# First-wave weights cast into SBUF and copied to DRAM from there, wd casts placed later, attention steps placed by a three-engine model, last block ended by row tiles

### What is the reference?

```python
# x: (4, 4096, 2048) f32, as 16384 rows; per core 2048 rows
Wr[i, j] = w0[i] * dv0 ** (j - i)   for j >= i, else 0     # dv clipped to 0.9..1
Wc[i, j] = w1[j] * dv1 ** (j - i)   for j >= i, else 0
attn(x) = x @ (Wr + Wc) + bias                 # two decaying running sums along the row
ffn(x)  = sparsify_2to4(silu(x @ w_gate) * (x @ w_up)) @ w_down   # 2048 -> 8192 -> 2048
# sparsify: of each four neighbours the two largest by magnitude stay
x = x + layernorm(attn(layernorm(x)))
x = x + layernorm(ffn(layernorm(x)))
```

### What was edited?

Four things change. (1) Each of the first 24 chunks is cast from DRAM into a wpk buffer, where the first wave uses it, and SyncE's queue copies it from there to guc for the waves after; there are nine buffers for the first nine chunks, six after that, and vT is laid out group by group so that its last part is free for the three extra ones. (2) The 64 casts of wd are issued beside the loads of the later chunks, two for each. (3) The order of the attention steps comes from a model of TensorE, ScalarE and VectorE, with no lead of its own; the variance of every attention row is now taken by ScalarE. (4) In the last block the last two eighths are done row tile by row tile, and the last two y tiles have buffers of their own.

```diff
+NL0 = 4 * K0
 NWP = 6
+NE = 3
+BUF = [n if n < NWP + NE else (n - NWP - NE) % NWP for n in range(NL)]
+PREV = [max([m for m in range(n) if BUF[m] == BUF[n]], default=-1) for n in range(NL)]
-            out += [(i - 1, YY), (i - 1, VV)]      # tile_steps(i): C0 of i stands ahead of them
+# plan(): at every moment the engine that is free first takes the slot's work if it is ready,
+# else the next attention step that is ready by the model
+US = {C0: 2.4, SC0: 4.5, SC1: 4.5, MW: 2.4, MB: 2.4, TT: 2.5, YY: 2.7, F1: 2.6, F2: 3.3,
+      F3: 2.2, R2: 3.4, V1: 3.7, V2: 2.3, CV: 2.0, TR: 1.7}
+CHUNK, SILU, HMUL, MASK, LOAD = 6.93, 0.95, 0.75, 7.0, 6.0
+VEC, SCA, TEN = plan()
...
 # SyncE
+            def keep_w(n):
+                y.wait_ge(d_wg[BUF[n]], landed(n))
+                y.dma_start(out=guc_d[n, :, :],
+                            in_=wpk[BUF[n]][:, :]).then_inc(d_gc[n], 16)
-            for n in range(NWP - 1):
-                load_w(n)
+            for n in range(6):
+                keep_w(n)
             for i in range(3):
                 store_y(i)
                 load_x(i + 4)
+                if i == 0:
+                    for n in range(6, NWP + NE):
+                        keep_w(n)
...
+                    if NWP + NE <= q + 7 < NL0:
+                        keep_w(q + 7)
+                    if NL0 <= q + NWP - 1 < NLW:
+                        load_w(q + NWP - 1)
...
 # GpSimd
-            for i in range(4):
+            for i in range(2):
                 p.wait_ge(d_x[i], 16)
-            for c in range(4 * K0):
-                for q in range(2):
-                    p.dma_start(out=guc_d[c, :, q * HB:(q + 1) * HB],
-                                in_=gu_d[c, :, q * HB:(q + 1) * HB]).then_inc(d_pc[c], 16)
             def load_w(n):
-                p.wait_ge(s_gu, LAST[n - NWP] + 1)
+                if PREV[n] >= 0:
+                    p.wait_ge(s_gu, LAST[PREV[n]] + 1)
+                    if PREV[n] < NL0:
+                        p.wait_ge(d_gc[PREV[n]], 16)
...
+            for m in range(NL0):
+                load_w(m)
             n = 0
-            for u in range(K0, NG * K0 - 1):
-                p.wait_ge(s_gu, 4 * u)
-                for _ in range(2):
-                    cast_wd(n)
-                    n += 1
             for m in range(NLW, NL):
                 load_w(m)
-                if n < 8 * NSC:
-                    cast_wd(n)
-                    n += 1
+                for _ in range(2):
+                    if n < 8 * NSC:
+                        cast_wd(n)
+                        n += 1
...
 # TensorE
-            for i in range(NG):
-                transposes(i)
...
+                    if last and sc >= NSC - 2:
+                        continue
+                if last:
+                    for rt in range(4):
+                        for q in range(2):
+                            down(b, NSC - 2, rt, q)
+                            down(b, NSC - 1, rt, q)
...
 # VectorE: a tile's steps, one after the other: C0, SC0, SC1, MW, MB, TT, then YY
-                elif step == ST and i >= NG:
-                    v.wait_ge(s_att, att(i, 6))
-                    for c in range(4):
-                        bn = v.bn_stats(st6a[i % 2][:, 6 * c:6 * c + 6],
-                                        S1[:, 512 * c:512 * c + 512])
...
-            for i, step in LEAD:
-                attn(i, step)
...
+                    for i, step in VEC[q]:
+                        attn(i, step)
                     v.wait_ge(s_silu, q + 1)
```

More of the change, by code:

```diff
@@ L50 @@
         LAST[load_of(_u, _r)] = 4 * _u + _r
[L53 to L59, removed]
-        out += [(i - 1, YY), (i - 1, VV)]
[L61 to L92, removed]
+BUF = [n if n < NWP + NE else (n - NWP - NE) % NWP for n in range(NL)]
+PREV = [max([m for m in range(n) if BUF[m] == BUF[n]], default=-1) for n in range(NL)]
+def cast_on_way(n):
+    return n < NL0 or n >= NLW
+def landed(n):
+    return (32 if cast_on_way(n) else 16) * sum(
+        BUF[m] == BUF[n] and cast_on_way(m) == cast_on_way(n) for m in range(n + 1))
@@ new lines, with plan, at, ready @@
+C0, SC0, SC1, MW, MB, TT, YY, F1, F2, F3, R2, V1, V2, CV, TR = range(15)
+CHAIN = [C0, SC0, SC1, MW, MB, TT]
+ACTS = [CV, R2, V1, V2, F3, F2, F1]
+US = {C0: 2.4, SC0: 4.5, SC1: 4.5, MW: 2.4, MB: 2.4, TT: 2.5, YY: 2.7, F1: 2.6, F2: 3.3,
+      F3: 2.2, R2: 3.4, V1: 3.7, V2: 2.3, CV: 2.0, TR: 1.7}
+CHUNK, SILU, HMUL, MASK, LOAD = 6.93, 0.95, 0.75, 7.0, 6.0
+def plan():
+    vec, sca, ten = ([[] for _ in range(NSLOT)] for _ in range(3))
+    end, x_in, chunk, silu, hmul = {}, {i: 6.0 + 4.0 * i for i in range(4)}, {}, {}, {}
+    nxt = [0] * 15
+    def at(i, k):
+        return 0.0 if i < 0 else end.get((i, k), 1e9)
+    def ready(i, k):
+        return {F1: max(x_in.get(i, 1e9), at(i - 1, F2)), F2: at(i, F1),
+                F3: max(at(i, F2), at(i - 1, SC1)), R2: at(i, TT), V1: at(i, YY),
+                V2: max(at(i, V1), at(i - 1, TR)), CV: at(i, TR),
+                TR: max(at(i, V2), at(i - 1, CV)),
+                C0: max(at(i, F3), at(i - 1, TT)),
+                SC0: max(at(i, C0), at(i - 1, YY) if i == NG else 0.0),
+                SC1: max(at(i, SC0), at(i - 1, YY)), MW: at(i, SC1), MB: at(i, MW),
+                TT: at(i, MB), YY: at(i, R2)}[k]
+    def give(table, q, i, k, t):
+        end[i, k] = t + US[k]
+        nxt[k] += 1
+        table[q].append((i, k))
+        return end[i, k]
+    tp = ta = tv = 0.0
+    qp = qa = qv = 0
+    while nxt[CV] < NT:
+        t = min(tp, ta, tv)
+        if t == tp:
+            g, sp = UNITS[qp // 4]
+            free = qp < 3 or hmul.get(qp - 3, 1e9) <= t
+            has_v = sp or qp % 4 or at(4 * g + 3, CV) <= t
+            i = nxt[TR]
+            if i < NT and ready(i, TR) + 0.5 <= t and (free or not has_v):
+                tp = give(ten, qp, i, TR, t)
+            elif free and has_v:
+                tp = chunk[qp] = t + CHUNK
+                qp += 1
+            else:
+                tp += 0.1
+        elif t == ta:
+            todo = [k for k in ACTS if nxt[k] < NT and ready(nxt[k], k) + 0.5 <= t]
+            if chunk.get(qa, 1e9) <= t and (qa < 2 or hmul.get(qa - 2, 1e9) <= t):
+                ta = silu[qa] = t + SILU
+                qa += 1
+            elif todo:
+                i, k = nxt[todo[0]], todo[0]
+                ta = give(sca, qa, i, k, t)
+                if k == V2 and i in X_NEXT:
+                    x_in[X_NEXT[i]] = max(ta, at(i, YY) + LOAD) + LOAD
+            else:
+                ta += 0.1
+        else:
+            n = sum(nxt[k] for k in CHAIN)
+            if silu.get(qv, 1e9) <= t:
+                tv = hmul[qv] = t + HMUL
+                qv += 1
+                tv += MASK if qv % 4 == 0 else 0.0
+            elif nxt[YY] < NT and ready(nxt[YY], YY) + 0.2 <= t:
+                tv = give(vec, qv, nxt[YY], YY, t)
+            elif n < 6 * NT and ready(n // 6, CHAIN[n % 6]) + 0.1 <= t:
+                tv = give(vec, qv, n // 6, CHAIN[n % 6], t)
+            else:
+                tv += 0.1
+    return vec, sca, ten
@@ L100 @@
 X_PREV = {i: (i - 4 if i < 7 else i - 3) for i in range(4, NT)}
[L103 to L110, removed]
+X_NEXT = {X_PREV[i]: i for i in X_PREV}
+VEC, SCA, TEN = plan()
+Y_AT = {i: q for q in range(NSLOT) for i, k in VEC[q] if k == YY}
+V_AT = {i: q for q in range(NSLOT) for i, k in SCA[q] if k == V2}
+for _g in range(NG):
+    assert all(any(i == j for _q in range(4 * K0 * _g + 1) for j, _ in TEN[_q])
+               for i in range(4 * _g, 4 * _g + 4)), _g
 NSC = 8
@@ L194, in build_core @@
         vT = AA("vT", KT * R, BF16, R2_)
-        wpk = [AA(f"wpk{i}", KT * 256, BF16, R3 + 8192 * i) for i in range(NWP)]
+        wpk = [AA(f"wpk{i}", KT * 256, BF16,
+                  R3 + 8192 * i if i < NWP else R2_ + 32768 + 8192 * (i - NWP))
+               for i in range(NWP + NE)]
         h = [AA(f"h{i}", 4 * G, BF16, R4 + 4096 * i) for i in range(3)]
@@ L208, in build_core @@
             [R1 + 32768, R2_, R2_ + 16384, R2_ + 32768, R3 + 32768])]
-        yb = [AA(f"yb{i}", D, F32, R2_ + 49152 + 8192 * i) for i in range(2)]
+        yb = [AA(f"yb{i}", D, F32,
+                 R2_ + 49152 + 8192 * i if i < 2 else R3 + 32768 + 8192 * (i - 2))
+              for i in range(4)]
         zb = AA("zb", 4 * D, F32, R4)
@@ L221, in build_core @@
         d_c = sem("d_c")
+        d_eye = sem("d_eye")
         d_cg = sem("d_cg")
@@ L224, in build_core @@
         d_y = [sem(f"d_y{i}") for i in range(4)]
-        d_pc = [sem(f"d_pc{i}") for i in range(4 * K0)]
+        d_gc = [sem(f"d_gc{i}") for i in range(NL0)]
         d_w = [sem(f"d_w{i}") for i in range(NWP)]
-        d_wg = [sem(f"d_wg{i}") for i in range(NWP)]
+        d_wg = [sem(f"d_wg{i}") for i in range(NWP + NE)]
         d_hs = [sem(f"d_hs{i}") for i in range(3)]
@@ L231, in build_core @@
         d_hb = [sem(f"d_hb{i}") for i in range(NSC)]
-        d_yb = [sem(f"d_yb{i}") for i in range(2)]
```

(208 more changed lines are left out.)

87 lines of the change are left out of this document (22 added, 65 removed).

### Where does the old version spend its time?

The page is one execution under the profiler, slowest core; times in us unless marked ns, Lnnn a source line. Parts: engine busy times, 40 slices in busy tenths (PEclk is TensorE's granted clock), DMA queues, the critical chain, the costliest instruction groups (busy, mean ns, idle before and its releaser), DMA issues.

```text
span 2984.9 us, 31018 instructions; the slowest of 8 cores (2974.2 to 2984.9 us)
## 1 busy us (share of the span) xinstructions
PE 2705.2 (91%) x12544; PEld 1226.4 (41%) x12544; DVE 976.6 (33%) x1106; ACT 561.7 (19%) x785; POOL 120.2 (4%) x230
## 2 busy tenths in 40 slices
PE   0066698899999999999999999999999999999995
PEld 0032243344444444444444444444444444444442
DVE  6455477677332233233233223323001001001002
ACT  5453354653200000000000000000001001001002
POOL 3000000000001000000000000000000000000000
PEclk9998899999999999999999999999999999999998
DMA  9999997776879463364264244042847656657632
GB/s 162 161 169 195 205 291 219 212 227 181 224 201 181 86 106 60 61 106 65 56 106 72 49 78 78 15 122 95 305 184 256 236 196 255 228 208 253 230 122 85
DMA packets 78973, 473.40 MB, mean 159 GB/s; under 512 B 8688, under 2 KB 8688, under 8 KB 50288
## 3 DMA queue, kind: packets, MB, share of 16 engines
q1 hardware_dynamic: 46288, 336.65, 33.1%
q0 software_dynamic: 32544, 134.76, 28.1%
HBM read 506.50 MB, written 125.83 MB: 212 GB/s over the span
## 4 chain that ended last, share of the span: by engine, by line
PE 75%; DMA 9%; DVE 6%; ACT 5%; issue 3%; another core or an unknown queue 2%; SPq 0%; POOL 0%; ACTq 0%; DVEq 0%; POOLq 0%
PE ps L522 29%; PE ps L493 23%; PE ps L496 23%; DMA yd<-xt 5%; DMA xt<-x 2%; DMA guc<-gu 2%; DMA wpk<-guc 1%; ACT L761 1%; DVE S L567 1%; DVE st6a L582 1%; DVE xt L591 1%; ACT vst L729 1%; DVE h L612 1%; ACT sg L761 0%
## 5 line engine op out<-in xcount | busy, mean ns | idle before, releaser
L493 PE MATMUL ps<-vT,wpk 128*128 128x512 bf16 x4096 | 1569.5, 383 | 83.6 <-DMA wpk<-guc 47.9
L496 PE MATMUL ps<-vT,wpk 128*128 128x512 bf16 x4096 | 1568.9, 383 | 0.0
L522 PE MATMUL ps<-wdb,hsb 128*128 128x512 bf16 x4096 | 884.2, 379 | 0.0
L493 PEld LDWEIGHTS ps<-vT,wpk 128*128 128x128 bf16 x4096 | 404.2, 99 | 583.9 <-issue 112.6
L496 PEld LDWEIGHTS ps<-vT,wpk 128*128 128x128 bf16 x4096 | 404.0, 99 | 489.9 <-issue 18.3
L522 PEld LDWEIGHTS ps<-wdb,hsb 128*128 128x128 bf16 x4096 | 400.8, 98 | 483.3
L612 DVE TENSOR_TENSOR h<-sg,ps 128x512 bf16<-128x512 f32 x256 | 175.7, 687 | 1074.6 <-ACT sg L761 1072.8
L761 ACT ACTIVATE sg<-ps 128x512 f32<-128x512 f32 x256 | 151.5, 598 | 1255.3 <-PE ps L496 1253.8
L812 DVE BATCH_NORM_STATS2 st6z<-zb 128x6 f32<-128x512 f32 x64 | 43.1, 689 | 700.3 <-ACT zb L794 700.3
L467 PE MATMUL ps<-eye_s,vst 128*128 128x128 bf16 x256 | 21.7, 252 | 166.1 <-ACT vst L740 166.1
L794 ACT COPY zb<-ps 128x512 f32<-128x512 f32 x64 | 36.9, 583 | 714.9 <-PE ps L522 714.9
(11 more groups left out here) (61 smaller groups left out, 766.6 us busy)
## 6 DMA issues: line engine op xcount, KB each, us to landing
wdb<-wdc SPq DMA_DIRECT2D x64, 2048.0 KB, 8.5
wpk<-guc SPq DMA_DIRECT2D x96, 1024.0 KB, 11.6
wpk<-gu POOLq DMA_DIRECT2D x80, 512.0 KB, 13.0
hsd<-h SPq DMA_DIRECT2D x64, 512.0 KB, 5.0
wdc<-wd POOLq DMA_DIRECT2D x64, 512.0 KB, 17.4
hsb<-hsd SPq DMA_DIRECT2D x32, 1024.0 KB, 11.1
guc<-gu POOLq DMA_DIRECT2D x48, 512.0 KB, 154.1
xt<-x SPq DMA_DIRECT2D x16, 1024.0 KB, 15.2
```

Of the source, the lines that this page charges most:

```text
L493: t.matmul(gp[q % 3], wp[:, 256 * k:256 * k + 128], mv, start=(k == 0), stop=(k == KT - 1), skip_group_check=True)
L496: mm = t.matmul(pp[q % 3], wp[:, 256 * k + 128:256 * k + 256], mv, start=(k == 0), stop=(k == KT - 1), skip_group_check=True)
L522: mm = t.matmul(z, hsb[sc][:, c * G + rt * 128:c * G + rt * 128 + 128], wdb[n % NWB][:, c * HD + q * 512:c * HD + q * 512 + 512], start=(s ...
```

### How long did it take before?

| what | value |
| --- | --- |
| time, median of 3 runs | 2991.69 us (2991.17 to 2992.86) |
| profiled execution: its time, and the span of its slowest core | 2986.44 us, 2984.9 us |
| TensorE busy | 2705.2 us (91%) |
| VectorE busy, ScalarE busy | 976.6 us, 561.7 us |
| last matmul ends | 2948.1 us |
| last wait for yb, the y tile read back, begins and lasts | 2960.85 us, 10.81 us |
| TensorE idle until vst (L467) | 166.1 us, longest 56.8 |
| TensorE idle until DMA wpk<-guc (L493) | 47.9 us, longest 9.6 |
| TensorE idle until VectorE's h (L493) | 34.4 us, longest 12.5 |

### Faster or slower?

New time over old: 0.9879, so faster.

| | before | changed |
| --- | --- | --- |
| time, median | 2992.28 us | 2958.03 us |
| profiled execution: time, span of its slowest core | 2986.44, 2984.9 us | 2958.03, 2956.4 us |
| first 128x512 matmul starts | 161.3 us | 169.2 us |
| 24th chunk's Silu on ScalarE (end of the first wave) | 416.6 us | 434.1 us |
| 100th chunk's Silu | 993.6 us | 978.5 us |

The ratio is 0.9879, 95% interval 0.9862 to 0.9896: 1.2% faster, a little over a third of what was forecast. (Executions in which the cores of one die ran at a lower clock are left out of every comparison.) The last matmul of before ends at 2954.95 us in the timeline; the 2948.1 us that stand for it in the table on the kernel before are only where the chain of waits left TensorE.

A forecast was written before the change was run, and what follows sets the result against it. The prediction took the DMA engines as the first wave's limit. It summed 51 + 30 - 8 + 18 = 91 us gained, so about 2900 us, expecting 2850 to 2940.

The forecast's parts named there:

- The start: Before the first chunk: YY of tile 3 needs no fifth x tile, so the chunk starts near 124 us, not 161.3.
- The first wave: First 24 chunks: DMA engines limit; fifteen chunks remain from 131 us; ends near 345 us, not 396; 51 us gained, start included.
- The rival that the prediction named: First wave: six reused buffers wait on SyncE's ordered queue; 18 us a chunk, end near 460, about 3015 us; slower 0.04.
- Waves two to four: 450 to 800 us: shorter VectorE tiles and leaving wd casts win 30 of 48 us, less 8 for buffers and copies.
- The end: After the last matmul: of 37 us, the 10.8 us yb wait goes and the last row tile stands alone; 18 us.

The follow-up runs named there:

- late-x model: Against the changed kernel, the attention-order model was told that a y store and an x load take 30 us each instead of 6: 2853.47 us, ratio 0.9533.

### Why the forecast of 91 us met a gain of 34

**Main cause.** The attention order is fixed at build time, by a model that gives a y store and an x load 6 us each. Under the first wave's traffic the first store took 18.5 us and the load behind it 12.5 us, and SyncE issued that store 35 us after y was complete, since it stood behind six copies of weight chunks to DRAM, each waiting for its cast. ScalarE therefore met the first step of the fifth tile long before it had landed and idled 51.1 us with tiles 1 to 3 unfinished; up to 440 us it idled 141.8 us that way, VectorE starved behind it, and TensorE waited for vst and h. As a cast waits for a buffer that TensorE has used, the casts stopped as well: with nine chunks in SBUF the tenth was asked for only at 179.4 us. With nothing changed but the model's 6 us, made 30 us, the kernel took 2853.5 us, 104 us less than the changed kernel, and ScalarE's waits for x fell to 29.5 us. With SyncE's queue alone reordered, so that x comes earlier, it took 2895.6 us, 62 us less. With both it took 2851.3 to 2854.9 us, no better than with the model alone. So what costs is the gap between when the order asks for x and when x lands; either side closes it, wholly or in part.

**The start: wrong.** The prediction said that the new order needs no fifth tile for YY of tile 3 (VectorE's step that makes its y), so that the first chunk would start near 124 us instead of 161. That is so in VectorE's list, but in ScalarE's list the first steps of the fifth, sixth and seventh tiles stand in front of the second norm (V1) of tiles 1, 2 and 3. The first matmul came at 169.2 us, 8 us later than before. With the model's x times raised, ScalarE still waited 6.4 us for the fifth tile ahead of V1 of tile 3, and the first matmul came at 128.6 us; with SyncE's queue reordered as well, no x tile was waited for and it came at 122.6 us. So 124 is about what an order gives that never stands for the fifth tile. The step that failed was reading the place of the fifth tile on one engine, not on all three.

**The first wave: wrong, and the largest miss.** Fifteen chunks at 14 us each of DMA work from 131 us on were to end the wave near 345 us, a gain of 51 us by that count. It ended at 434.1 us; the kernel before had it at 416.6 us, not at the 396 worked out from matmul counts. The term of 51 us was in truth a loss of 17.5. From 300 to 440 us the DMA engines stood at a share of 0.66 and moved 194 GB/s, so they were no limit. The step that failed was to take their work as the only limit and leave out how x comes through the same queue. With the model's x times raised the DMA share was 1.02 from 175 to 300 us and the wave ended at 325.8 us, 19 us ahead of the 345. So the DMA engines' work is a limit there, but its terms were off in both directions. By estimate a chunk took 11.8 us and not 14: the cast measured 7.3 and the copy 3.0 us instead of 8.6 and 3.9 (last section), and the 1.5 for x, y and h is kept. So swapping a read of each chunk for a write did not leave the work as it was. And the tenth cast could not start at 131 us; it was asked for at 138.0, when TensorE had used the first chunk. Fifteen times 11.8 from there gives 315 us, and that is when the last cast landed; the wave ended some 10 us behind it.

**The rival that the prediction named: half right.** It had the copies in SyncE's one ordered queue as the danger, but through the six weight buffers, and gave the wave's end as 460 us (434.1 came). TensorE never waited for a weight in the first wave of the changed kernel; the x tiles behind the copies did the waiting. The Trainium skill, DMA: Bandwidth & Descriptors, section Anatomy of one DMA — SWDGE (gpsimd) path, says that a semaphore wait happens on the issuing sequencer before dispatch, not in the DMA engines. The trace agrees: SyncE spent 49.4 us on six copies, with a y store behind them ready for 35 us. Moving only the copies that are issued between the chunks gave 40 us.

**Waves two to four: the right way, too small, and in part for the wrong reason.** Forecast were 30 us less 8. From the 24th to the 100th chunk the changed kernel took 544.4 us, the one before 577.0, so 32.6 us were won: 44 up to the 96th chunk (549.4 to 505.2), less 11.6 on the last four, where the first late chunk came late. The prediction gave the leaving wd casts as one of its two reasons. With them alone put back the time was 2959.3 to 2961.1 us, within 3 us of the changed kernel's: about 10 of the 44 us went (514.8 instead of 505.2), and the 11.6 came back, as the casts no longer stood beside the first late chunks. So some 34 of the 44 us come from the order of the steps and VectorE's shorter tile (the bn_stats of twelve tiles went to ScalarE); those two were not told apart.

**The end: right in kind, a little large.** 18 us were forecast and 13.4 came (30.0 less 16.6 us behind the last matmul). The 37 us that it started from were counted from 2948 us, 7 us ahead of the last matmul. The wait for yb is gone, but it held VectorE for 8.2 us, not for 10.8; how the rest divides was not tested.

The sum by these stages: 17.5 us lost up to the 24th chunk, 32.6 won up to the 100th, 13.4 at the end, 28.5 us between the two profiled spans (2984.9 and 2956.4), and 34 between the medians.

### What carries over to other kernels?

When the order of an engine's work is fixed in advance, the times it assumes for transfers should be those of the loaded queue, the wait to be issued included: here the guess of 6 us stopped every tile behind the late one, and one of 30 us was worth 104 us. Test such a model by raising one transfer time and looking at the time of the kernel. And before a DMA engine's share is used as the bound of a stage, ask of each transfer which queue issues it, and what that queue is waiting for ahead of it.

### What did the hardware show that was not expected?

The traffic of this first wave was cheaper through SBUF. DMA queues from 0 to 300 us in the kernel with the late-x model (packets, MB, share of 16 engines); in the kernel before they moved 22.13 MB at 60.7% and 29.30 MB at 36.6%:

```profile
q0 software_dynamic: 7009, 25.56, 59.3%
q1 hardware_dynamic: 6234, 41.11, 38.6%
```

59.3% of 300 us for 25.56 MB is 7.3 us per chunk of 1.05 MB cast from DRAM into SBUF, where casting from DRAM to DRAM took 8.6 us; 38.6% for 41.11 MB is 3.0 us per 1.05 MB of plain traffic (copies, x, y and h together), before 3.9 us. Both kernels had the engines 97 to 98% busy in that stretch, and the second moved 66.7 MB instead of 51.4. The changed kernel itself, with the engines 82% busy there, has the same costs (21.18 MB at 49.1%, 35.89 MB at 33.3%: 7.3 and 2.9 us), so in these runs they do not hang on how full the engines are. That DRAM is relieved is a guess; no run here took the two ends apart.
